# Last layer of a four-layer network on one core: down weights and up weights requested separately, chunk 6 moved into the last feed-forward half step, chunk 7 alone behind it

### What is the reference?

```python
# end of the second layer
x = x + f_alpha * (silu(n @ gate_w.T) * (n @ hidden_w.T) @ out_w.T + out_b)   # n: conditioned RMS norm of x
# third layer: weights of each sequence b, computed earlier from its condition
down = relu(einsum('bld,bnd->bln', x, Wd_b) + bd)      # 256 -> 128
x = x + einsum('bln,bdn->bld', down, Wu_b) + bu        # 128 -> 256
# fourth layer
m = mean(x, -1); v = mean((x - m) ** 2, -1)
out = (x - m) * rsqrt(v + 1e-5) * weight + bias + tanh(cond @ lin_w.T + lin_b)
return out * weight + bias
```

### What was edited?

The requests for down weights and up weights become two functions with a semaphore each. The first two requests for down weights are made when the last weighing is done (`o_ready`), those for up weights where all four stood before (`ya_ready`); later, down weights are requested when a down product has freed the buffer. Chunk 6 of the last layer joins chunks 4 and 5 in the last half step of the feed-forward. The step without a feed-forward is replaced by a written-out `close` on each engine, with chunk 7 and what is left of chunks 5 and 6. In it VectorE adds the last feed-forward half and does the Newton steps of chunks 6 and 7, which GpSimd did.

```diff
-        w_ready = [sem("b_w0"), sem("b_w1")]
-
-        def load_generated(sp, c, par):
...
+        wd_ready, wu_ready = [sem("b_wd0"), sem("b_wd1")], [sem("b_wu0"), sem("b_wu1")]
+
+        def generated_rows(c):
+            return scratch.rearrange("(h b) q n -> h b (q n)", h=2)[:, span(c, CB)]
+
+        def load_down(sp, c):
+            rows, par = generated_rows(c), c % 2
             for h in range(2):
...
+                sp.dma_start(wd[:, par, h], rows[h, :, 0:BN * D // 2].rearrange("b (p n) -> p b n", n=BN)).then_inc(wd_ready[par], 16)
+
+        def load_up(sp, c):
+            rows, par = generated_rows(c), c % 2
             for h in range(2):
                 sp.dma_start(wu[par][h * 64:(h + 1) * 64],
...
+                             rows[h, :, BN * D // 2:BN * D].rearrange("b (p n) -> p b n", n=D)).then_inc(wu_ready[par], 16)
...
-                    return (2 * (u - UNITS - 1), 2 * (u - UNITS - 1) + 1) if u > UNITS else None
+                    return {UNITS + 1: (0, 1), UNITS + 2: (2, 3), UNITS + 3: (4, 5, 6)}.get(u)
...
-                    for u in range(FF_LAG, UNITS + FF_LAG + 1):
+                    for u in range(FF_LAG, UNITS + FF_LAG):
                         engine_iter(u, ...)
+                    close()
# SyncE
+                        sp.wait_ge(o_ready, UNITS * 2)
+                        for c in range(2):
+                            load_down(sp, c)
                         sp.wait_ge(ya_ready, UNITS)
                         for c in range(2):
-                            load_generated(sp, c, c)
+                            load_up(sp, c)
                         def load_next(c):
+                            sp.wait_ge(down_ready, c - 1)
+                            load_down(sp, c)
                             sp.wait_ge(up_ready, c * 2 - 2)
-                            load_generated(sp, c, c % 2)
+                            load_up(sp, c)
# GpSimd
                                 newton_last(last[0])
-                            if last and last[1] == CHUNKS - 1:
-                                newton_last(last[1])
+                        def close():
+                            newton_last(CHUNKS - 3)
# ScalarE
                             if last:
                                 square_last(last[1])
+                            if last and len(last) > 2:
+                                relu(last[2])
+                            if last:
                                 root_last(last[1])
+                        def close():
+                            relu(CHUNKS - 1)
+                            square_last(CHUNKS - 2)
+                            root_last(CHUNKS - 2)
+                            square_last(CHUNKS - 1)
+                            root_last(CHUNKS - 1)
# VectorE
                                 finish_last(last[0])
-                            if last and last[1] == CHUNKS - 1:
-                                finish_last(last[1])
+                        def leave_and_add(c, half):
+                            for t in range(HALVES):
+                                n = c * 4 + half * 2 + t
...
+                                nc.vector.tensor_tensor(ys4, o4, over_tokens(cv[:, ALPHA_F, t, span(c, CB)]), ALU.mult).then_inc(f_scaled, 1)
...
+                                nc.vector.tensor_tensor(xs, xs, f_ys[:, t], ALU.add).then_inc(f_done, 1)
+                        def newton_last(c):
+                            dve.wait_ge(l_root, c * 3 + 3)
+                            dve.wait_ge(zr_ready, c)
+                            nc.vector.tensor_tensor(l_nt[:], l_mse[:], l_y0[:], ALU.mult).then_inc(l_newton, 1)
+                            for step in (1, 2):
...
+                                nc.vector.tensor_tensor(l_nt[:], l_nt[:], l_y0[:], ALU.mult).then_inc(l_newton, 1)
...
+                            nc.vector.tensor_tensor(l_nt[:], l_y15[:], l_nt[:], ALU.subtract).then_inc(l_newton, 1)
+                        def close():
+                            leave_and_add(CHUNKS - 1, 1)
+                            widen(CHUNKS - 2)
+                            center(CHUNKS - 2)
+                            finish_last(CHUNKS - 3)
+                            widen(CHUNKS - 1)
+                            center(CHUNKS - 1)
+                            newton_last(CHUNKS - 2)
+                            finish_last(CHUNKS - 2)
+                            newton_last(CHUNKS - 1)
+                            finish_last(CHUNKS - 1)
# TensorE
                         def down_last(c):
-                            pe.wait_ge(w_ready[c % 2], (c // 2 + 1) * 64)
+                            pe.wait_ge(wd_ready[c % 2], (c // 2 + 1) * 32)
                         def up_last(c):
+                            pe.wait_ge(wu_ready[c % 2], (c // 2 + 1) * 32)
                             if last:
                                 mean_last(last[1])
+                            if last and len(last) > 2:
+                                down_last(last[2])
                             if ff:
                                 feed_output(*ff)
                             if last:
                                 variance_last(last[1])
+                            if last and len(last) > 2:
+                                up_last(last[2])
+                        def close():
+                            down_last(CHUNKS - 1)
+                            mean_last(CHUNKS - 2)
+                            up_last(CHUNKS - 1)
+                            variance_last(CHUNKS - 2)
+                            mean_last(CHUNKS - 1)
+                            variance_last(CHUNKS - 1)
```

More of the change, by code:

```diff
@@ L475, in build @@
         wu = (place("wu0", [P, CB, D], F32, UPHI_AT), place("wu1", [P, CB, D], F32, END_AT))
-        w_ready = [sem("b_w0"), sem("b_w1")]
-        def load_generated(sp, c, par):
-            rows = scratch.rearrange("(h b) q n -> h b (q n)", h=2)[:, span(c, CB)]
-            half = BN * D // 2
+        wd_ready, wu_ready = [sem("b_wd0"), sem("b_wd1")], [sem("b_wu0"), sem("b_wu1")]
[3 more added lines that the diff above has]
+            rows, par = generated_rows(c), c % 2
             for h in range(2):
-                sp.dma_start(wd[:, par, h], rows[h, :, 0:half].rearrange("b (p n) -> p b n", n=BN)).then_inc(w_ready[par], 16)
+                sp.dma_start(wd[:, par, h], rows[h, :, 0:BN * D // 2].rearrange("b (p n) -> p b n", n=BN)).then_inc(wd_ready[par], 16)
+        def load_up(sp, c):
+            rows, par = generated_rows(c), c % 2
             for h in range(2):
                 sp.dma_start(wu[par][h * 64:(h + 1) * 64],
-                             rows[h, :, half:2 * half].rearrange("b (p n) -> p b n", n=D)).then_inc(w_ready[par], 16)
+                             rows[h, :, BN * D // 2:BN * D].rearrange("b (p n) -> p b n", n=D)).then_inc(wu_ready[par], 16)
         def layer0_attention():
@@ L626, in ff_part, with schedule_a @@
                     return ((u - FF_LAG) // 2, (u - FF_LAG) % 2) if FF_LAG <= u < UNITS + FF_LAG else None
-                def schedule_a(fill, engine_iter):
+                def schedule_a(fill, engine_iter, close):
                     for u in range(FF_LAG):
                         fill(u, chain_of_unit.get(u), chain_of_unit.get(u + 1))
-                    for u in range(FF_LAG, UNITS + FF_LAG + 1):
+                    for u in range(FF_LAG, UNITS + FF_LAG):
                         engine_iter(u, u < UNITS, u + 1 < UNITS, 0 < u <= UNITS, chain_of_unit.get(u), chain_of_unit.get(u + 1), ff_part(u), last_part(u))
+                    close()
                 with nc.Block() as block:
@@ L866, in _ @@
                         n.pool_gamma(pool, k)
-                        schedule_a(fill, it)
+                        schedule_a(fill, it, close)
                     @block.scalar
@@ L1569, in it @@
                                 finish_last(last[0])
-                            if last and last[1] == CHUNKS - 1:
-                                finish_last(last[1])
+                        def leave_and_add(c, half):
+                            for t in range(HALVES):
+                                n = c * 4 + half * 2 + t
+                                dve.wait_ge(f_out, n + 1)
+                                dve.wait_ge(f_done, n - 1)
+                                ys4, o4 = (a.rearrange("p (b k) -> p b k", b=CB) for a in (f_ys[:, t], bank[t][:]))
+                                nc.vector.tensor_tensor(ys4, o4, over_tokens(cv[:, ALPHA_F, t, span(c, CB)]), ALU.mult).then_inc(f_scaled, 1)
+                                dve.wait_ge(f_scaled, n + 1)
+                                dve.wait_ge(f_done, n)
+                                xs = x[:, t, span(c, T)]
+                                nc.vector.tensor_tensor(xs, xs, f_ys[:, t], ALU.add).then_inc(f_done, 1)
[4 more added lines that the diff above has]
+                            for step in (1, 2):
```

(5 more changed lines are left out.)

### What does the profiler show before the change?

How to read it: one execution, slowest core, us unless ns; L and a number is a source line. 1 busy time by engine, 2 the same in 40 slices (tenths; PEclk the granted TensorE clock), 3 DMA queues, 4 the chain that set the end, 5 groups by cost and what they waited for, 6 DMA issues and landing times. The chain is left out here.

```text
span 996.3 us, 22065 instructions
## 1 busy us (share of the span) xinstructions
PE 884.3 (89%) x9106; PEld 670.9 (67%) x9106; DVE 686.1 (69%) x787; ACT 506.8 (51%) x704; POOL 469.3 (47%) x313
## 2 busy tenths in 40 slices
PE   4889999999999877728999999999999887999982
PEld 3756666666666446726778788777888666887871
DVE  6476696696788966765888878878886642555423
ACT  4434344343453345546766677676655623543411
POOL 1351221221222534565787776778773733524324
PEclk9989999999999897778999999999999997999956
DMA  9413324334243352000000000000000027646701
GB/s 299 131 37 117 116 86 129 89 124 127 87 128 120 95 174 73 13 11 2 13 14 12 13 7 8 13 13 13 13 13 13 2 57 159 144 106 148 170 21 42
DMA packets 59787, 73.46 MB, mean 74 GB/s; under 512 B 20720, under 2 KB 45296, under 8 KB 59120
## 3 DMA queue, kind: packets, MB, share of 16 engines
q1 hardware_dynamic: 59696, 72.15, 26.6%
HBM read 46.57 MB, written 21.36 MB: 68 GB/s over the span
## 5 line engine op out<-in xcount | busy, mean ns | idle before, releaser
L389 PE MATMUL bank<-norm_hi,ff_hi 128*128 128x512 f32 x256 | 111.1, 434 | 11.5 <-DVE f_h L1414 10.6
L875 ACT ACTIVATE g<-bank 128x512 f32<-128x512 f32 x64 | 38.3, 599 | 155.1 <-PE bank L391 155.0
L391 PE MATMUL bank<-norm_hi,ff_lo 128*128 128x512 f32 x256 | 100.9, 394 | 0.0
L390 PE MATMUL bank<-norm_lo,ff_hi 128*128 128x512 f32 x256 | 100.7, 393 | 0.0
L1190 DVE TENSOR_TENSOR h<-bank,g 128x512 f32<-128x512 f32 x64 | 44.2, 691 | 78.2 <-PE bank L391 77.8
L747 POOL TENSOR_TENSOR pT_lo<-pr,pT_hi 128x1024 bf16<-128x1024 f32 x32 | 78.7, 2463 | 25.8 <-ACT pT_hi L984 25.8
L391 PE MATMUL bank<-norm_hi,k_lo 128*128 128x512 f32 (+1 forms) x256 | 88.8, 347 | 0.0
L1414 DVE TENSOR_TENSOR f_h<-bank,f_g 128x512 f32<-128x512 f32 x64 | 43.8, 684 | 65.2 <-PE bank L391 62.1
L1419 DVE TENSOR_TENSOR f_lo<-f_h,f_hi 128x512 fp32r<-128x512 f32 x64 | 71.6, 1119 | 12.0 <-ACT f_hi L1006 12.0
L389 PEld LDWEIGHTS bank<-norm_hi,ff_hi 128*128 128x128 f32 x256 | 48.9, 191 | 28.3 <-DVE f_h L1414 15.7
L389 PE MATMUL bank<-norm_hi,k_hi 128*128 128x512 f32 x128 | 62.9, 491 | 4.8 <-DVE up_lo L401 2.4
(11 more groups left out here) (224 smaller groups left out, 2657.5 us busy)
## 6 DMA issues: line engine op xcount, KB each, us to landing
raw_a<-in_genW SPq DMA_DIRECT2D x64, 256.0 KB
generated<-raw_b SPq DMA_DIRECT2D x32, 512.0 KB, 3.1
wd<-generated SPq DMA_DIRECT2D x16, 512.0 KB, 5.9
wu<-generated SPq DMA_DIRECT2D x16, 512.0 KB, 8.8
x<-in_xT SPq DMA_DIRECT2D x8, 512.0 KB, 13.5
vB<-vT SPq DMA_DIRECT2D x64, 64.0 KB
out_T<-o SPq DMA_DIRECT2D x16, 256.0 KB, 2.6
raw_a<-in_upT SPq DMA_DIRECT2D x4, 512.0 KB, 8.2
```

Source lines behind the costliest of these rows:

```text
L389: nc.tensor.matmul(out_, w_hi, hi, start=start, stop=False)
L390: nc.tensor.matmul(out_, w_hi, lo, start=False, stop=False)
L391: return nc.tensor.matmul(out_, w_lo, hi, start=False, stop=stop)
```

### How fast was the old version?

| what | value |
|---|---|
| time, median of 3 runs | 997.73 us (997.35 to 997.75) |
| the profiled execution's own time | 997.95 us |
| its span | 996.3 us |
| busy over the span: PE / DVE / ACT / POOL | 884.3 / 686.1 / 506.8 / 469.3 us |
| last product of the last weighing (L1812) | starts at 802.33 us, takes 0.23 us |
| last-layer steps from 943 us on, mean of one | widen half L1489 747 ns, sum L1494 816 ns, centring L1501 1221 ns, scaling L1507 1226 ns, output half L1512 749 ns (DVE) |
| feed-forward steps near there | scaling of the output half L1435 692 ns (DVE), adding it L769 1268 ns (POOL) |
| chunk 7's variance product L1928, four matmuls | from 979.00 us, 3.80 us |
| granted TensorE clock, 943 to 960 / 960 to 974 / 974 to 997 us | 0.69 / 0.65 / 0.63 |

### Faster or slower?

Run time went down by 2.6%.

The kernel takes 970.63 us (median of 4 runs, 969.38 to 974.13) against 997.54 us for the kernel before on the same chip: a ratio of 0.974, with a 95% interval of 0.9717 to 0.9763. The profiled executions differ by about as much: their spans are 969.0 and 996.3 us.

The account below looks back on a forecast made before the run. TensorE was taken to set the pace, then a nearly serial tail: feed-forward end near 940 us, tail near 31, last store 3.3, span 974; plus 2 for the clock and 1.7 between span and time: 978 us, range 970 to 987.

Parts of the forecast that it names:

- The wait at chunk 0's down product: Last layer's start: requesting down weights earlier removes the 4.8 us wait and half the product's slowdown, 6.5 us in all.
- The last feed-forward product: End of the feed-forward on TensorE: it ends near 940 us, including 3.5 us for chunk 6's down product ahead of it.
- The new tail: After the last feed-forward product: chunk 7's Newton and finish end near 31 us; the last store adds 3.3 us.
- The clock in the tail: TensorE idles between tail steps and products had doubled at 0.63 to 0.69 of the clock: 2 us added.
- Moving chunk 6's products into the half step: Chunk 6's down product ahead of the last feed-forward output costs 3.5 us, TensorE being full there.
- The Newton steps on VectorE: In the tail, chunk 7's Newton takes four steps of 0.7 us in place of GpSimd's 1.27 us.
- The strongest way to be slower: Chunk 6's products displace feed-forward, VectorE carries the tail in order, old 49 us follow 946.3 us: about 1001 us; slower 0.03.

### Why was the prediction right on the size, and where it missed?

The prediction was faster by 20 us, 978 us in a range of 970 to 987 us; the kernel took 970.63 us, 27 us less than before and at the lower edge of the range. Of the 7.4 us between the forecast and the time, 3.2 us lie ahead of the tail, 2 us in the tail and 2 us in a term that was added for the clock. The main cause of the measured outcome is the order of the instructions in the written-out close: with that order alone put back, the changed kernel took 988.8 us. Most of the rest is chunk 0's down product no longer waiting for weights that it does not use: that alone took the kernel before from 996.3 to 988.2 us. No run gave the new order alone to the kernel before.

- **The wait at chunk 0's down product: the size roughly right, the cause wrong.** The prediction put the gain down to requesting the down weights earlier and counted 6.5 us. The product ended 8.35 us earlier: the wait of 4.8 us went, and the product took 3.52 instead of 7.09 us, the whole difference instead of the half that was counted. What held it was one semaphore for four transfers, counted to 64. With the semaphores apart and every request where it was, it started at 821.5 us; with the early request as well, at 821.4 us, and the times were 988.2 and 987.5 us, which their intervals don't tell apart. That the number came near was luck: the change held both, and the part that the prediction did not name gave the gain. The early request was only just not needed: without it the product's first weight load waited 0.65 us, to 821.3 us. The failed step is the sentence that gave the gain to the request: the trace named a transfer of up weights as the releaser, and that was to be read as a wait too wide, not as a transfer too late.
- **The half speed behind the wait.** Before, TensorE was idle from 822.03 to 826.86 us, and the granted clock, 1.00 (2.4 GHz) up to 826 us, was 0.50 (1.2 GHz) from 828 us on (windows; the granted clock is the third number from the end):

```profile
824.00:826.00 2.00, 0.00 (x0) 0.00 (x0) 0.00 (x0) 0.00 (x0) 0.00 (x0) 1.00 1.18 190
...
828.00:830.00 2.00, 2.00 (x11) 2.00 (x10) 0.00 (x0) 0.00 (x0) 0.00 (x0) 0.50 1.20 289
```

With useless products put into the waits it stayed at 1.00, and the product then took 3.79 us. The Trainium skill, "TensorE: Matmul & The Clock Gate", section "HAM oscillation — how this bites in real kernels", describes products that start slow behind a wait for a DMA; this trace agrees.
- **The last feed-forward product: 3.2 us earlier than forecast.** The terms put it at 939.8 us and it ended at 936.62. Chunk 6's down product costs 3.52 us ahead of it as forecast, but chunk 0's down product gained 1.85 us more than was counted, and 1.35 us come behind that product: the feed-forward products that followed it had also run at half the clock (0.50 from 834 to 836 us before), which the prediction left out.
- **The new tail: right.** Forecast 31 us, measured 29.0, against 50.1 before. The forecast followed each engine's new order and so held the main effect without naming it as the largest term: TensorE goes through to chunk 7's down product at once, 5.2 us after the last feed-forward product, where it came 17.3 us after it before. Of the 21.1 us that the tail became shorter, 18.2 come back when the order alone is put back. What the order does is take two queues out of line: widening chunk 6 stood behind finishing chunk 5, which waited for a root and four GpSimd steps, and chunk 7's down product stood behind the mean that the widening feeds. That VectorE instead of GpSimd adds the last feed-forward half was not run by itself; before, GpSimd ended it at 945.42 us, 2.6 us after the last feed-forward product and so sooner than chunk 7's down product can start even now; nothing shows that it held the tail. The Trainium skill, "PSUM — Partial Sum Buffer", section "Engine vs sequencer instructions", says that the queues of ScalarE, VectorE and GpSimd are strictly first in, first out and that products start in program order; the trace agrees: with the old order put back the widening started 7.8 us after its product had ended (946.74 and 938.94 us), with VectorE idle for most of it.
- **The clock in the tail: 2 us were added, and none came due.** In the profiled execution the granted clock stayed at 1.00 until the last product. That was close: two variants (both products of chunk 6 behind the feed-forward; the Newton steps back on GpSimd) had the same wait of 2.40 us ahead of chunk 7's variance and ran it at half the clock, in 3.80 and 3.60 us instead of 1.98. Before, the clock was at 0.50 from 949.5 to 967 us; useless products in the old waits shortened the old tail by 7.5 us with the old order kept. With the old order put back in the changed kernel, chunk 7's down product again took 6.72 instead of 3.57 us, and it, the two variances and chunk 6's mean together about 7 us more than in the changed kernel. So a part of the order's 18 us is TensorE at its full clock; no run tells the two apart.
- **Moving chunk 6's products into the half step** was written down as the cost of 3.5 us that makes the tail short. The runs don't show that: with both products put behind the half step and the close as changed, the kernel took 973.8 us, 3.2 us more, and chunk 7's down product started 1.2 us later, counted from chunk 0's; a variance at half the clock is 1.8 us of the rest. Nearly all that the products cost ahead of the last feed-forward product they cost behind it.
- **The Newton steps on VectorE** were rightly counted as a gain: back on GpSimd, the kernel took 975.7 us, with a tail of 33.1 us. Of the 4.1 us that the tail is longer, 2.7 us are chunk 7's Newton on the path, and the rest is chunk 6's together with a variance at half the clock.
- **The strongest way to be slower** was the old tail of 49 us behind a last feed-forward product 3.5 us later than before. The old order gives nearly that tail (47.2 us), but not the later start: the product ended 9.1 us earlier than before (933.71 us), since the gain at chunk 0 stays, and the kernel took 988.8 us.

The gains of the order, the Newton steps and the clock overlap, so they aren't to be added up: each was measured with the others in place.

### What carries over to other kernels?

Where a product waits for a transfer, look first at what its semaphore counts: one semaphore for several transfers makes the first user wait for the last of them, and splitting it gave here all that was measured with an earlier request as well (988.2 and 987.5 us). In a tail that several engines share, write down each engine's queue and look for work that is ready but stands behind work that waits; here the order was worth 18 us and the work moved some 3 us. A wait ahead of TensorE's products can cost twice, once as the wait (4.8 us here) and once as products at half the clock behind it (3.6 us more for the first).

### What did the runs show of the hardware that was not expected?

The clock did not go by the length of the last wait alone. In the kernel before, TensorE waited only 0.78 us between chunk 6's down and up product, after being busy from 943 to 948 us, and in the up product the granted clock went to half:

```profile
949.00:949.50 0.50, 0.50 (x5) 0.50 (x6) 0.00 (x0) 0.00 (x0) 0.42 (x2) 0.80 0.07 16
949.50:950.00 0.50, 0.50 (x5) 0.50 (x4) 0.00 (x0) 0.00 (x0) 0.50 (x1) 0.50 0.00 0
```

In the changed kernel with chunk 6's two products put behind the last feed-forward half step, they had a wait of 0.82 us between them and kept the full clock:

```profile
937.50:938.30 0.80, 0.00 (x1) 0.04 (x1) 0.00 (x0) 0.69 (x1) 0.80 (x1) 1.00 0.00 0
938.30:940.00 1.70, 1.70 (x16) 1.70 (x16) 0.00 (x0) 0.00 (x0) 1.59 (x2) 1.00 0.00 0
```

Nor did a wait of the same length always cost the same: ahead of chunk 7's variance TensorE waited 2.40 us in the changed kernel, in the one with chunk 6's two products behind the half step and in the one with the Newton steps on GpSimd, and the variance took 1.98, 3.80 and 3.60 us. What makes the difference stays open; no run was made for it.
